# Transposes moved from TensorE to VectorE blocks and DMA in a four-layer graph network

### What does this kernel compute?

```python
def attention(x, Wq, bq, Wk, bk, Wv, bv, Wf, bf, adj):       # 6 heads of 64
    q, k, v = heads(x @ Wq + bq), heads(x @ Wk + bk), heads(x @ Wv + bv)
    scores = einsum('bhqd,bhkd->bhqk', q, k) / sqrt(64)
    probs = softmax(scores + where(adj, 0.0, -9e15)[:, None])
    return merge(einsum('bhqk,bhkd->bhqd', probs, v)) @ Wf + bf

def gat(x, adj, W, b, w_src, w_dst, H_w, H_b):               # 12 heads of 32
    h = einsum('bnd,ade->bane', x, W)
    th = tanh(h)
    z = th @ w_src + swapaxes(th @ w_dst, 2, 3)
    z = where(adj, leaky(z, 0.2), -999.0)
    out = elu(merge(einsum('banm,bame->bane', softmax(z), h) + b))
    gate = sigmoid(x @ H_w.T + H_b)
    return gate * out + (1.0 - gate) * x

x = layernorm(x + attention(x, L0...)); x = layernorm(x + gat(x, L1...))
x = layernorm(x + attention(x, L2...)); x = layernorm(x + gat(x, L3...))
```

### Which lines change?

Most of the transposes leave TensorE. VectorE transposes the 32x32 blocks of a tile; a store to DRAM and a load with rearranged rows put the blocks in their places. This holds for two of three groups of GAT probabilities (units 4 to 29), for y (units 4 to 28) and for the whole second pair's x. The exponentials of the turned groups are written with strides so that the blocks come out in the wanted order, and the rows of some weights are permuted on the way in. GpSimd takes over the low part of y in those units and of x from unit 4 on. The bias of the gate is split in two parts in 64 rows and added by one more matmul in `gate_proj`; `gate_tanh` reads PSUM. Weight slots go from 8 to 7 and staging tiles from 3 to 2; weights are cut by output columns. All step lists are ordered anew, with 77 `warm` steps for 56. The diff, cut to its core:

```diff
-WSLOTS, NSTAGE, BANKS = 8, 3, 6
+WSLOTS, NSTAGE, BANKS = 7, 2, 6
+TURNED, GSOON, GLATE = (1, 2), 4, UNITS - 2
+SOON, LATE, EARLY = 4, UNITS - 3, 4
...
+        yb, yT = sb("yb", [128, D]), sb("yT", [128, D])
+        Lb = sb("Lb", [128, len(TURNED), GB * 128])
...
+        y_turns = lambda v: SOON <= v < LATE
+        turns = lambda v, t: t in TURNED and GSOON <= v < GLATE
+        blocks_T = lambda ap: ap.rearrange("(q r) (b n) -> (r b) q n", q=4, b=4)
+        by_q = lambda ap: ap.rearrange("p (q n) -> p q n", q=4)
...
+            def turn_x(v):
+                sp.wait_ge(d_xb, v + 1)
+                dma(x_turned[v], xb[:, :]).then_inc(s_xb, 16)
+
+            def turn_y(v):
+                sp.wait_ge(d_yb, v + 1)
+                dma(y_turned[v], yb[:, :]).then_inc(s_yb, 16)
+
+            def load_y_T(v):
+                sp.wait_ge(s_yb, 16 * (v - SOON + 1))
+                if v > SOON:
+                    sp.wait_ge(g_yTl, v - SOON)
+                dma(by_q(yT[:, :]), blocks_T(y_turned[v])).then_inc(s_yT, 16)
+
+            def turn_g(v, t):
+                sp.wait_ge(d_gb[t], v - GSOON + 1)
+                dma(g_turned[TURNED.index(t)][v], Lb[:, TURNED.index(t), :]).then_inc(s_gb[t], 16)
+
+            def load_g(v, t):
+                sp.wait_ge(s_gb[t], 16 * (v - GSOON + 1))
+                if v >= NPG:
+                    sp.wait_ge(p_av, v - NPG + 1)
+                dma(by_q(group(ptG, v, NPG, t)), blocks_T(g_turned[TURNED.index(t)][v])).then_inc(s_gT[t][v % NPG], 16)
...
-            def x_T(v):
...
             def gate_proj(v):
...
+                split3(bank["gate_proj", v][:, 0:D], yTh[:, v % NYT], yTl[:, v % NYT], Wh, v, more=True)
+                if v % GRAPHS == 0:
+                    pe.wait_ge(d_bh, half(v) + 1)
+                mm(bank["gate_proj", v][:, 0:D], spread[:, :], bh[:, half(v), :], start=False, stop=True).then_inc(p_g, 1)
...
             def gat_exp(v, c):
...
-                    done = av(L[:, v % NL, a, :], bank[f"logits{t}", v][:, i * 128:(i + 1) * 128], ACT.Exp,
-                              bias=mG[:, v % NG, a:a + 1], accum_out=lG[:, v % NG, a:a + 1])
+                    to, z_ = L[:, v % NL, a, :], bank[f"logits{t}", v][:, i * 128:(i + 1) * 128]
+                    if turns(v, t):
+                        to = group(L, v, NL, t).rearrange("p (b a c) -> p a c b", b=4, a=GB)[:, i]
+                        z_ = z_.rearrange("p (c b) -> p c b", b=4)
+                    done = av(to, z_, ACT.Exp, bias=mG[:, v % NG, a:a + 1], accum_out=lG[:, v % NG, a:a + 1])
...
             def att_norm(v):
...
+                if not y_turns(v):
+                    if v > 0:
+                        dve.wait_ge(*yb_read(v - 1))
+                    vec.tensor_scalar(yb[:, :].rearrange("p (t r b) -> p b t r", t=KT, b=4),
+                                      bank["out_proj", v][:, 0:D].rearrange("p (b t r) -> p b t r", t=KT, b=4),
+                                      mv[:, v % 2, 0:1], rs[:, v % 2, :], ALU.subtract, ALU.mult).then_inc(d_yb, 1)
...
+            def y_blocks(v):
+                dve.wait_ge(d_y, v + 1)
+                dve.wait_ge(*yb_read(v - 1))
+                vec.transpose(yb[:, :], y[:, v % NY, :]).then_inc(d_yb, 1)
...
-            def gate_bias(v):
...
+            def gat_blocks(v, t):
+                dve.wait_ge(a_eG[2 * t], v + 1)
+                dve.wait_ge(a_eG[2 * t + 1], v + 1)
+                if v > GSOON:
+                    dve.wait_ge(s_gb[t], 16 * (v - GSOON))
+                vec.transpose(Lb[:, TURNED.index(t), :], group(L, v, NL, t)).then_inc(d_gb[t], 1)
...
+            def x_blocks(v):
+                dve.wait_ge(d_res, v + 1)
+                if v > 0:
+                    dve.wait_ge(s_xb, 16 * v)
+                vec.transpose(xb[:, :], tail[:, v % NTAIL, :]).then_inc(d_xb, 1)
...
+            def y_T_low(v):
+                pool.wait_ge(a_yTh, v + 1)
+                g.tensor_tensor(nodes(yTl[:, v % NYT, :, :]), by_t(yT[:, :]), nodes(yTh[:, v % NYT, :, :]), ALU.subtract).then_inc(g_yTl, 1)
```

More of the change, by code:

```diff
@@ new lines @@
+gat_probs_T0@14:4 probs_T0@18 logits2@15:5 probs_T1@18 logits1@15:4 weighted_T@14:3 scores@19 context@18:1
+logits0@15:2 o_back@14:3 h_proj@16:0 gate_proj@16:5 q_T_01@21:1 v_proj@20:4 src_dst@16:1 out_proj@18:5 k_T_01@21:1
+h_proj@17:4 logits1@16:1 logits2@16:2 logits0@16:0 probs_T1@19 gat_probs_T0@15:3 probs_T0@19 gate_proj@17:4 scores@20
+context@19:3 weighted_T@15:4 v_proj@21:1 src_dst@17:3 o_back@15:4 out_proj@19:5 v_proj@22:2 logits2@17:0
+gat_probs_T0@16:1 qk_T_2@23:3 logits1@17:1 probs_T0@20 k_T_01@23:4 logits0@17:2 h_proj@18:0 probs_T1@20
@@ new lines @@
+logits2@20:3 logits0@20:1 probs_T1@23 gat_probs_T0@19:2 h_proj@21:0 probs_T0@23 out_proj@22:2 weighted_T@19:4
+scores@24 context@23:4 src_dst@21:5 gate_proj@21:0 v_proj@25:3 gat_probs_T0@20:1 o_back@19:0 logits2@21:4
+out_proj@23:2 logits0@21:3 probs_T1@24 probs_T0@24 logits1@21:1 v_proj@26:5 scores@25 weighted_T@20:5 context@24:0
+o_back@20:5 h_proj@22:4 q_T_01@27:1 out_proj@24:2 gate_proj@22:0 src_dst@22:4 qk_T_2@27:1 probs_T0@25
+gat_probs_T0@21:0 probs_T1@25 logits2@22:3 logits0@22:1 logits1@22:5 k_T_01@27:4 h_proj@23:0 scores@26 context@25:4
@@ new lines @@
+warm@49:6 warm@50:6 warm@51:6 warm@52:6 warm@53:6 warm@54:6 warm@55:6 warm@56:6 warm@57:6 warm@58:6 warm@59:6
+gat_probs_T1@30:3 src_dst@31:2 warm@60:6 warm@61:6 warm@62:6 warm@63:6 warm@64:6 warm@65:6 weighted_T@29:2
+logits1@31:3 logits0@31:5 gat_probs_T2@30:4 logits2@31:0 o_back@29:2 gat_probs_T0@30:1 warm@66:6 warm@67:6 warm@68:6
+warm@69:6 weighted_T@30:1 gate_proj@31:4 o_back@30:3 warm@70:1 gat_probs_T0@31:5 gat_probs_T1@31:1 gat_probs_T2@31:0
+warm@71:2 warm@72:2 warm@73:2 warm@74:2 weighted_T@31:2 warm@75:5 warm@76:5 o_back@31:2
@@ new lines @@
+att_max1@30 src_dst_terms@27 att_norm@28 gat_divide@25 y_blocks@28 context_low@29 src_dst_out@27 gat_blocks1@26
+gat_blocks2@26 att_reciprocal@30 gat_norm@24 v_bias@31 elu@25 att_sum@29 elu_less_y@25 mask2@27 att_stats@29
+gat_max2@27 mask1@27 att_mean_var@29 gat_max1@27 mask0@27 att_max0@31 gat_stats@25 gat_blocks1@27 gat_blocks2@27
+context_low@30 gat_mean_var@25 gat_reciprocal@26 att_max1@31 gat_max0@27 src_dst_terms@28 att_reciprocal@31
+att_norm@29 h_bias@28 gat_divide@26 src_dst_out@28 att_sum@30 elu@26 elu_less_y@26 y_T_low@29 att_stats@30
@@ new lines @@
+att_divide1@29 att_divide0@29 residual@31 gate_product@24 y_T_low@27 gat_rstd@23 gated_sum@24 gate_weight@25
+src_dst_product@27 att_rstd@28 src_dst_parts@27 gat_rstd@24 gate_weight@26 att_divide1@30 att_divide0@30
+gate_product@25 gated_sum@25 y_T_low@28 att_rstd@29 src_dst_product@28 src_dst_parts@28 att_divide1@31 att_divide0@31
+gat_rstd@25 gate_product@26 gated_sum@26 att_rstd@30 src_dst_product@29 gate_weight@27 src_dst_parts@29
+gate_product@27 gated_sum@27 att_rstd@31 src_dst_product@30 gate_weight@28 src_dst_parts@30 gat_rstd@26
@@ L371 @@
-dst_rows@28 store@24 dst_rows@29 dst_rows@30 store@25 dst_rows@31 store@26 store@27 store@28 store@29 store@30
-store@31
+weight1@0 weight0@0 load_x_T@0 load_x_T@1 bias_columns@0 weight2@0 weight2@1 weight0@1 weight1@1 load_x_T@2 load_x_T@3
+constants@0 weight0@2 load_adj@0 weight2@2 load_x_T@4 bias_rows@0 weight1@2 gate_bias_rows@0 weight2@3 weight0@3
+load_x_T@5 weight1@3 load_adj@1 weight0@4 bias_rows@1 load_x@0 weight0@5 load_x_T@6 head_selectors@0 load_x@1
+weight1@4 weight2@4 weight1@5 load_x_T@7 load_x@2 weight2@5 load_x@3 load_x_T@8 weight1@6 weight0@6 gate_bias_rows@1
@@ new lines @@
+load_x_T@9 bias_rows@2 weight2@6 load_x@4 weight1@7 dst_rows@0 load_x@5 load_x@6 load_x_T@10 weight1@8 dst_rows@1
+load_x@7 dst_rows@2 load_x_T@11 turn_x@0 turn_y@4 store@0 load_x@8 load_y_T@4 load_x_T@12 dst_rows@3 turn_y@5
+weight0@7 weight2@7 load_y_T@5 dst_rows@4 load_x_T@13 turn_g2@4 load_x@9 turn_g1@4 turn_y@6 load_g2@4 load_g1@4
+load_y_T@6 load_x@10 turn_x@1 dst_rows@5 weight0@8 turn_y@7 store@1 turn_x@2 load_y_T@7 turn_g2@5 dst_rows@6 turn_g1@5
+store@2 load_x_T@14 load_g1@5 load_g2@5 load_x@11 turn_y@8 dst_rows@7 load_y_T@8 load_x@12 turn_x@3 store@3 turn_g2@6
@@ new lines @@
+turn_g1@6 load_g2@6 load_x_T@15 load_g1@6 turn_g2@7 load_g2@7 dst_rows@8 turn_g1@7 turn_y@9 load_x_T@16 load_g1@7
+load_x@13 load_y_T@9 turn_x@4 store@4 turn_y@10 load_x@14 load_x_T@17 turn_g1@8 load_y_T@10 turn_x@5 dst_rows@9
+turn_g2@8 load_x@15 weight1@9 load_g1@8 load_g2@8 store@5 weight2@8 turn_g1@9 load_x_T@18 weight2@9 store@6 weight0@9
+turn_x@6 turn_y@11 dst_rows@10 load_y_T@11 turn_g2@9 load_g1@9 weight0@10 load_x@16 load_g2@9 turn_g2@10 turn_y@12
+dst_rows@11 turn_g1@10 load_y_T@12 load_g2@10 load_g1@10 weight2@10 load_x_T@19 load_x@17 turn_x@7 store@7 turn_y@13
@@ new lines @@
+load_x_T@20 dst_rows@12 turn_g1@11 load_y_T@13 weight1@10 load_x_T@21 turn_g2@11 weight2@11 turn_x@8 load_g1@11
+store@8 load_g2@11 turn_g2@12 load_g2@12 turn_y@14 turn_g1@12 dst_rows@13 store@9 load_x@18 weight0@11 load_y_T@14
```

(107 more changed lines are left out.)

758 lines of the change are left out of this document (358 added, 400 removed).

### Where does the old version spend its time?

The page is one execution under the profiler, slowest core; times in us unless marked ns, Lnnn a source line. Parts: engine busy times, 40 slices in busy tenths (PEclk is TensorE's granted clock), DMA queues, the critical chain, the costliest instruction groups (busy, mean ns, idle before and its releaser), DMA issues.

```text
span 535.2 us, 15990 instructions; the slowest of 8 cores (532.6 to 535.2 us)
## 1 busy us (share of the span) xinstructions
PE 521.1 (97%) x5160; PEld 483.8 (90%) x5160; DVE 465.7 (87%) x1268; ACT 476.2 (89%) x1765; POOL 298.4 (56%) x482
## 2 busy tenths in 40 slices
PE   8999999999999999999999999999999999999993
PEld 8989989999999999999999999999999999998772
DVE  3576898989989999989999899898989889899986
ACT  4666899998899999999998999998899799999893
POOL 0035637574565576665655655667565528577652
PEclk9999999999999999999999999999999999999997
DMA  7985012220211210102101010001100111000001
GB/s 194 229 255 135 2 33 76 76 61 3 61 47 31 59 33 21 34 29 61 32 31 32 18 31 18 32 32 32 31 18 16 33 32 33 16 19 15 19 32 61
DMA packets 19266, 27.06 MB, mean 51 GB/s; under 512 B 3504, under 2 KB 18736, under 8 KB 19184
## 3 DMA queue, kind: packets, MB, share of 16 engines
q1 hardware_dynamic: 19184, 26.03, 17.4%
HBM read 19.44 MB, written 6.29 MB: 48 GB/s over the span
## 4 chain that ended last, share of the span: by engine, by line
PE 86%; DMA 5%; ACT 5%; issue 1%; DVE 1%; SPq 1%; POOL 1%; POOLq 0%; ACTq 0%; DVEq 0%
PE W L601 12%; PE W L602 12%; PE W L603 12%; PE W L764 7%; PE W L592 5%; PE W L594 5%; PE W L593 5%; PE S L682 5%; PE W L778 4%; PE W L703 4%; PE W L754 4%; PE S L689 4%; DMA xT<-in_xT 3%; ACT L L909 2%; PE W L721 2%; PE W L788 2%
## 5 line engine op out<-in xcount | busy, mean ns | idle before, releaser
L909 ACT ACTIVATE L<-W,mG 128x128 f32<-128x128 f32 x384 | 141.3, 418 | 2.7 <-DVE mG L1089 2.1
L1185 POOL TENSOR_TENSOR pT<-pT,rT 128x384 f32<-128x384 f32 x64 | 53.6, 855 | 99.6 <-DVE rT L1007 99.5
L909 ACT ACTIVATION_READ_ACCUMULATOR L<-W,mG 128x1 f32 x384 | 98.0, 259 | 0.0
L1080 DVE COPY_PREDICATED_SCALAR W<-nota,masked 128x512 f32 x96 | 70.9, 744 | 11.0 <-ACT W L898 10.5
L1201 POOL TENSOR_TENSOR hw<-th,rows 128x768 f32<-128x768 f32 x32 | 59.1, 1845 | 37.7 <-ACT th L893 37.0
L860 ACT ACTIVATE pT<-S,mT 128x128 f32<-128x128 f32 x192 | 69.5, 404 | 1.0 <-DVE mT L1000 0.8
L1089 DVE TENSOR_REDUCE mG<-W 128x4 f32<-128x512 f32 x96 | 65.1, 681 | 1.1
L917 ACT ACTIVATE ptG<-W 128x512 f32<-128x512 f32 x96 | 59.6, 638 | 5.5 <-PE W L764 5.2
L898 ACT ACTIVATE W<-W 128x512 f32<-128x512 f32 x96 | 57.2, 619 | 1.1 <-PE W L754 0.8
L764 PE MATMUL W<-ident,L 128*128 128x128 f32 x384 | 57.1, 274 | 0.8 <-ACT L L909 0.5
L1000 DVE CUSTOM_DVE_ANT_0 S<-S,nota 128x128 f32<-128x128 f32 x192 | 49.9, 316 | 1.7 <-PE S L682 1.6
(11 more groups left out here) (167 smaller groups left out, 1877.7 us busy)
## 6 DMA issues: line engine op xcount, KB each, us to landing
x<-in_x SPq DMA_DIRECT2D x16, 192.0 KB, 3.5
mid<-tail SPq DMA_DIRECT2D x16, 192.0 KB, 2.4
x<-mid SPq DMA_DIRECT2D x16, 192.0 KB, 2.6
out<-tail SPq DMA_DIRECT2D x16, 192.0 KB, 2.0
xT<-in_xT SPq DMA_DIRECT2D x13, 192.0 KB, 3.5
ws<-in_L_gnn_Wq SPq DMA_DIRECT2D x6, 192.0 KB, 5.6
ws<-in_L_gnn_Wk SPq DMA_DIRECT2D x6, 192.0 KB, 6.2
ws<-in_L_gnn_Wv SPq DMA_DIRECT2D x6, 192.0 KB, 7.0
```

The lines of the kernel that those rows point to most:

```text
L909: done = av(L[:, v % NL, a, :], bank[f"logits{t}", v][:, i * 128:(i + 1) * 128], ACT.Exp, bias=mG[:, v % NG, a:a + 1], accum_out=lG[:, v % ...
L1080: vec.copy_predicated(four(bank[f"logits{t}", v][:, :]), nota[:, v % GRAPHS, :].unsqueeze(1).to_broadcast([128, GB, 128]), masked[:, :].un ...
```

### How fast was the old version?

| | before |
|---|---|
| median of 3 executions | 536.73 us (536.7 to 537.36) |
| profiled execution, its own time | 537.1 us |
| its span, slowest core | 535.2 us (cores 532.6 to 535.2) |
| mean granted TensorE clock, cores | 0.994 to 0.997 |
| busy: TensorE / weight loads | 521.1 (97%) / 483.8 us (90%) |
| busy: VectorE / ScalarE / GpSimd | 465.7 (87%) / 476.2 (89%) / 298.4 us (56%) |
| chain that ended last | TensorE 86%, DMA 5%, ScalarE 5% |
| DMA | 27.06 MB, mean 51 GB/s |

### Did it help?

Change in run time: +0.64%.

| | before | after |
|---|---|---|
| median | 536.73 us | 540.62 us (539.19 to 541.49, 5 runs) |
| ratio to before, 95% interval | | 1.0064 (1.004 to 1.0088) |
| span of the profiled execution | 535.2 us | 539.7 us |
| busy: TensorE / weight loads | 521.1 / 483.8 us | 512.6 / 458.5 us |
| busy: VectorE / ScalarE / GpSimd | 465.7 / 476.2 / 298.4 us | 484.3 / 453.4 / 353.2 us |

What follows compares the result with a forecast made beforehand. TensorE was taken to bound the kernel before, VectorE to be fullest after. The middle's 409 / 0.97 = 422 us instead of 440, plus 95 us of head and drain, perhaps 1 us less, gave 516 us, range 502 to 532.

Steps and rivals of the forecast that it cites:

- TensorE bounds the kernel between 60 and 500 us: From 60 to 500 us TensorE is busy for 439.66 of 440 us, with VectorE at 401.02 and ScalarE at 411.92.
- 40 us leave TensorE: Transposes leaving TensorE (31, 12 and 7.9 us) against 11 us of added bias matmuls; some 400 us stay in the middle.
- VectorE gains 8 us: Middle: VectorE loses 17.4, 14 and 16 us, gains 31 + 19 us block transposes, about 5 us normalisations; 409 us.
- ScalarE loses 33 us: ScalarE drops 52 evictions of 0.638 us, 33 us, and falls to about 379 us in the middle.
- The middle takes 409 / 0.97 = 422 us: From 60 to 500 us VectorE becomes the fullest engine, about 97% busy, so the stretch takes 422 us instead of 440.
- The head and the drain keep their 95 us, perhaps 1 us less: The time outside 60 to 500 us stays at 95 us or falls by perhaps 1 us.
- GpSimd gains 55 us and stays out of it: GpSimd takes on 53 passes of about 1 us, about 55 us, and stays far from full.
- The rival named: Block transposes at twice the price, or TensorE waiting on the DRAM chain: about 550 us; chance of slower 0.10.

### Why was the prediction wrong?

**Main cause.** The forecast took 18 us from the middle (60 to 500 us) and at most 1 us from the head and the drain. Measured from TensorE's scores of unit 4 to those of the last unit, the middle fell by 4.9 us (408.7 to 403.8 us, means of eight cores), and the stretches ahead of it and behind it grew by 2.4 and 6.3 us. The first failure is that time on one engine was priced at one to one: TensorE's until VectorE would be the fullest engine, VectorE's from there on. With 17 us of matmuls taken out of the kernel before, and nothing added, it became 0.31% (1.7 us) faster, a tenth. The same with 25 us less on VectorE gave 0.82%, and with 16.5 us less on ScalarE 1.02%, while the 25 us off VectorE alone gave nothing. So a part of what leaves TensorE turns into its waits for these two; what holds the rest, about half, is not shown. In the changed kernel TensorE's transposes fell by 34.6 us, but its unchanged steps took 18.7 us more, most of it waits. What the change added cost time too: with most of the block transposes on VectorE and of the moves through DRAM taken away the ratio was 0.9966 instead of 1.0064 (5 us), without the bias matmul 0.9983 (4 us), and without all of these 0.9832. So what the change added cost 12 us, and even without it the kernel stood only 9 us below the old one, where 21 were forecast with it in. The second failure is the longer head and drain: together 8.7 us, more than the whole slowdown of 0.64% (3.9 us). Their cause stays open.

**TensorE bounds the kernel between 60 and 500 us: right, and misread.** It was busy for 439.66 of 440 us, and 25 us off VectorE alone changed nothing (1.0002). But a busy TensorE at 99.9% is no measure of the margin. Its rows hold each matmul's tail: 0.34 us long, the next 0.17 us behind. The Trainium skill says in "Perfetto Trace Analysis", section "Tensor Engine Instruction (MATMUL, LD_WEIGHTS)", that the profiler estimates the end of a TensorE instruction; the trace agrees, as the ends overlap the next starts by half.

**40 us leave TensorE: a third of it did.** The step took busy time over count, 0.149 us for a transpose of probabilities and 0.166 us for one of y, as the cost of one, and made 51 us of them. In the timeline eight transposes in a row hold up the next step by 0.79 us, 0.10 us each, and the steps that went took 34.6 us with the waits around them. The bias matmul was put at 11 us and added 12.7 us to `gate_proj`, which is luck: 0.338 us is the length of a 384-column matmul with its tail, where the next starts 0.17 us behind it. This one cost more, 0.40 us, as its weight load of 0.18 us was not hidden under the matmul before it. The 21 more `warm` steps, 7.7 us, were left out of the sum; 14 of them, 5 us, stand between 60 and 476 us, where the kernel before has none. Some may only fill waits, and no run took them away. That makes 14 us net instead of 40.

**VectorE gains 8 us: it gained 18.6 us in all, 12.4 of them between 60 and 500 us.** The block transposes were priced like a 384-column pass at 0.465 us. They took 0.693 us for 512 columns and 0.555 to 0.563 us for 384, 58.6 us in all for the 50 forecast, and the normalisations with reordered writes 0.963 us each for the 0.667 us of the plain ones. Between 200 and 300 us VectorE was busy for 98.83 of 100 us. This was not decisive by itself: with the transposes cut to 32 columns VectorE had 35 us less and the kernel was only some 2 us faster, hardly more than the noise.

**ScalarE loses 33 us: it lost 22.8 us in all.** Its instructions overlap as TensorE's do. In the trace of the kernel before a copy of probabilities began at 318.83 us, was 0.62 us long, and the next instruction began at 319.31 us, 0.48 us later; 52 of them make 25 us. The exponentials, now written with strides, rose from 141.3 to 146.4 us of busy time.

**The middle takes 409 / 0.97 = 422 us: this step failed most.** It took the fullest engine for the one that sets the pace, at 97% busy, and TensorE, with 400 us of work, for one with room. VectorE was busy for 413.44 of 440 us, which is 94%, and TensorE, tails counted, for 427.05, which is 97%: no engine was full, and TensorE was not slack, as the bias matmul's 11.6 us on it were worth 4 us when left out. The four engines work through fixed lists of steps, and we read this as delays that one hands to the next. When most of VectorE's transposes, three quarters of the moves and the whole bias matmul were taken away from the changed kernel, it fell to 0.9832 of the old one, 2.3% less than before that, while the parts alone gave 1.0% (the first two together) and 0.8%.

**The head and the drain keep their 95 us, perhaps 1 us less: this failed too.** From the start to the scores of unit 4 the kernel took 70.3 us for 67.9 (means of eight cores), and from the scores of the last unit to the end 63.8 us for 57.5, where no two cores of a kernel are more than 1.0 us apart. The drain hardly shrank when what the change added was taken away: it took 63.2 us with the transposes cut to 32 columns and a quarter of the moves, and 63.8 us without the bias matmul as well. TensorE's steps left in it come to some 34 us of work in both kernels; what is new is their order, 12 more `warm` steps, the longer way of the last turned units and GpSimd's longer passes. No run parts these.

**GpSimd gains 55 us and stays out of it: right in size,** 298.4 to 353.2 us. Whether its longer passes in the chain of y cost something was not measured.

**The rival named, a dearer block transpose or waits in the chain through DRAM with about 550 us:** its direction came true, its size and most of its reason did not. The transposes were dearer by a sixth and not by two, and the moves cost some 3 us: with a quarter of their bytes the ratio was 1.0001.

What stays open: how much of the loss the step lists made. The changed kernel has its own lists, more `warm` steps, one weight slot and one staging tile fewer, and 55 us more on GpSimd, and every run kept the lists of its kernel and all of GpSimd's work. Their share in the 18.7 us, and in the 6.3 us of the drain, is not known, nor whether another order would turn more of the 34.6 us into time.

### What carries over to other kernels?

Before moving work off the fullest engine, leave a like amount of it out on the chip and time that: here 17 us off TensorE were worth 1.7 us, and 5.5 us with a like amount off ScalarE too, which would have warned against a forecast of 21 us. With three engines at 401 to 440 of 440 us, as here, time taken off two of them brought more than time off one, and moving work from one to the next lost. Compare the two kernels stretch by stretch, the head and the drain on their own: a new order of steps can lose there more than the middle gains. Cost a TensorE instruction by the distance to the next start in the timeline, not by busy time over count.

### What did the hardware show that was not expected?

- The matmul of the gate's bias, 64 rows deep with 384 columns, is 0.43 us long and the next step mostly starts 0.37 us behind it; its neighbours, 128 rows deep with the same columns, are 0.34 us long and 0.17 to 0.18 us apart. The Trainium skill says in "TensorE: Matmul & The Clock Gate", section "Why this matters for your kernels", that a single matmul of depth 32 takes the same time as one of depth 128. The trace agrees once the weight load is set apart: the load of 0.18 us starts with the bias matmul and not under the one before it, and 0.37 less 0.18 us is the 0.18 to 0.19 us of its neighbours. Why the load came late was not tested.
- A block transpose of VectorE from SBUF to SBUF took 0.693 us for 512 columns and 0.563 us for 384. From the two, we estimate 1.02 ns for a column and 0.17 us for an instruction; one of 32 columns took 0.198 us, where that gives 0.205. The Trainium skill says in "Vector Engine (DVE) Microarchitecture Reference", section "The reshape front-end and per-opcode configuration", that a transpose is pipelined to one element per cycle and lane, and the slope fits a steady stream. A normalisation of 384 columns whose output is written in another order took 0.963 us against 0.660 us in the plain order.
- Loads of 256 KB with rearranged rows landed 3.8 us after their issue, the plain stores of the same size after 2.9 us, at a DMA share of 0.44.
